# Mixer: every second sum of the two coefficient products moves from VectorE to GpSimd

## What was changed

For the odd chunks (`par` 1) the sum `w_pow + w_tmp` is issued by GpSimd right behind the chunk's two products, which it waits for, and announced on a semaphore of its own, `wp_ready`. For the even chunks it stays with VectorE and `w_ready`. TensorE, the loads of the coefficients and GpSimd's wait after the mixer count accordingly.

```diff
             def load_c_chunk(n, slot, first=False):
                 if not first:
-                    sp.wait_ge(S["w_ready"], n - STAGES + 1)
+                    sp.wait_ge(S["wp_ready" if slot % 2 else "w_ready"], (n - STAGES) // 2 + 1)
...
             def mix(g, par, first=False):
                 n = 2 * g + par
-                for ready in ("w_ready", "q1_ready", "q2_ready"):
+                for ready in ("q1_ready", "q2_ready"):
                     pe.wait_ge(S[ready], n + 1)
+                pe.wait_ge(S["wp_ready" if par else "w_ready"], g + 1)
...
-                    dve.wait_ge(S["w_mult"], n + 1)
-                    dve.wait_ge(S["wt_mult"], n + 1)
-                    V.tensor_tensor(w_pow[:, par], w_pow[:, par], w_tmp[:, par], ALU.add).then_inc(S["w_ready"], 1)
+                    if par == 0:
+                        dve.wait_ge(S["w_mult"], n + 1)
+                        dve.wait_ge(S["wt_mult"], n + 1)
+                        V.tensor_tensor(w_pow[:, par], w_pow[:, par], w_tmp[:, par], ALU.add).then_inc(S["w_ready"], 1)
                     piece_lo(n, k)
...
                                          gp[:, hs].unsqueeze(3).broadcast_to(sw), ALU.mult).then_inc(S[done], 1)
+                    if par:
+                        pool.wait_ge(S["w_mult"], n + 1)
+                        pool.wait_ge(S["wt_mult"], n + 1)
+                        Gp.tensor_tensor(w_pow[:, par], w_pow[:, par], w_tmp[:, par], ALU.add).then_inc(S["wp_ready"], 1)
...
-            pool.wait_ge(S["w_ready"], CHUNKS)
+            pool.wait_ge(S["w_ready"], CHUNKS // 2)
```

More of the change, by code:

```diff
@@ L210, in build @@
             "const_loaded ab_loaded c_loaded_0 c_loaded_1 c_loaded_2 c_loaded_3 w_loaded_0 w_loaded_1 w_loaded_2 w_loaded_3 table_step turns_ready table_sin logs_ready powers_ready table_ready gp_ready "
-            "q1_ready q2_ready w_mult wt_mult w_ready mixed h0_copied h0_stored_0 h0_stored_1 w_hi w_lo "
+            "q1_ready q2_ready w_mult wt_mult w_ready wp_ready mixed h0_copied h0_stored_0 h0_stored_1 w_hi w_lo "
             "h_loaded dq_masked dq_termed dq_sum ln_step var_ready rstd_ready xn_ready xt_pe xt_hi xt_lo "
```

## The computation

```python
A = jnp.exp(A_abslog + 1j * A_phase)
dtA = jnp.log(A)
Cc = C[..., 0] + 1j * C[..., 1]          # C is the image input x
Cc = Cc * (A - 1.0) / dtA
t = jnp.arange(L, dtype=jnp.float32)     # L = 1024
K = jnp.exp(dtA[:, :, None] * t)
K = jnp.einsum('chn,hnl->chl', Cc, K)
h = 2.0 * K.real                         # 32 images, 64 channels, 1024
```

## Baseline

| | before |
|---|---|
| median of 3 runs | 1136.9 us (1136.66 to 1137.02) |
| the profiled execution, its own time | 1136.7 us |
| span of its profile | 1134.9 us |
| PE, DVE, ACT, POOL busy over the span | 1046.3, 836.0, 513.5, 595.8 us |
| mixer, from the first matmul to the last (chain) | 32.6 to about 98 us |
| L1388 POOL, the two coefficient products | x32, 45.4 us, mean 1439 ns |
| L429 PE, half of the mixer's matmuls | x128, 41.3 us; idle before 36.3 us, after DVE L1016 |

### Its profile

The page is one execution under the profiler, slowest core; times in us unless marked ns, Lnnn a source line. Parts: engine busy times, 40 slices in busy tenths (PEclk is TensorE's granted clock), DMA queues, the critical chain, the costliest instruction groups (busy, mean ns, idle before and its releaser), DMA issues.

```text
span 1134.9 us, 21212 instructions
## 1 busy us (share of the span) xinstructions
PE 1046.3 (92%) x7392; PEld 559.4 (49%) x7392; DVE 836.0 (74%) x1607; ACT 513.5 (45%) x833; POOL 595.8 (52%) x518
## 2 busy tenths in 40 slices
PE   0894959999999999999999999999999985999998
PEld 0673435554555555454555555554555543455453
DVE  8997768777696868777686967777686747676765
ACT  6353556454636445454536455464536443222221
POOL 1673247374746547374746547374746544545441
PEclk9998889999999999999999999999999995999999
DMA  3586351423324143414224242423234076232201
GB/s 100 198 298 245 103 142 23 117 38 85 51 95 74 41 79 84 92 28 117 46 66 74 71 84 49 99 53 85 46 100 75 21 204 260 93 140 84 111 38 75
DMA packets 145436, 110.13 MB, mean 97 GB/s; under 512 B 112496, under 2 KB 131056, under 8 KB 145392
## 3 DMA queue, kind: packets, MB, share of 16 engines
q1 hardware_dynamic: 145392, 109.56, 35.6%
HBM read 51.85 MB, written 31.59 MB: 74 GB/s over the span
## 4 chain that ended last, share of the span: by engine, by line
PE 41%; DVE 24%; POOL 15%; issue 12%; ACT 4%; DMA 1%; SPq 1%; POOLq 0%; DVEq 0%; ACTq 0%
PE bank L451 22%; PE bank L644 13%; POOL s_work L1419 9%; POOL s_work L1428 4%; PE bank L442 4%; DVE s_work L1166 3%; DVE s_work L1011 3%; DVE s_weights L995 2%; POOL s_work L1423 2%; DVE s_work L1136 2%; ACT s_work L781 1%; DVE s_work L1143 1%; ACT s_work L799 1%; DVE s_work L1139 1%; SPq L314 1%
## 5 line engine op out<-in xcount | busy, mean ns | idle before, releaser
L451 PE MATMUL bank<-s_weights,s_work 128*128 128x512 f16 x3072 | 693.4, 381 | 5.9 <-DVE s_work L1024 5.6
L451 PEld LDWEIGHTS bank<-s_weights,s_work 128*128 128x128 f16 x3072 | 294.1, 98 | 340.8 <-DVE s_work L1024 6.4
L1419 POOL TENSOR_TENSOR s_work<-s_work 128x512 f32<-128x512 f32 x240 | 310.2, 1293 | 100.5 <-ACT s_work L799 88.3
L799 ACT ACTIVATE s_work<-s_work 128x512 f32<-128x512 uint16 x256 | 178.5, 716 | 131.2 <-POOL s_work L1419 75.3
L644 PE MATMUL bank<-s_weights 128*128 128x512 f16 x672 | 147.5, 379 | 0.0
L774 ACT ACTIVATE s_work<-s_work 128x512 f32<-128x512 f32 x64 | 40.4, 631 | 162.5 <-POOL s_work L1423 162.5
L1055 DVE SCALAR_TENSOR_TENSOR s_work<-bank,s_work 64x512 f16<-64x512 f32 x64 | 44.1, 689 | 84.9 <-ACT s_work L745 84.4
L644 PEld LDWEIGHTS bank<-s_weights 128*128 128x128 f16 x672 | 65.8, 98 | 76.1
L1423 POOL TENSOR_TENSOR s_work<-s_work 128x512 f32<-128x512 f32 x64 | 66.8, 1044 | 66.4 <-DVE s_work L1139 66.4
L1166 DVE TENSOR_SCALAR s_work<-s_work 128x512 uint16<-128x512 uint16 x256 | 93.6, 425 | 0.0
L1406 POOL TENSOR_TENSOR s_work<-s_work,s_eps 128x1 f32<-128x1 f32 x16 | 6.0, 375 | 163.1 <-DVE s_work L1034 163.1
(11 more groups left out here) (115 smaller groups left out, 1189.5 us busy)
## 6 DMA issues: line engine op xcount, KB each, us to landing
s_work<-h_scratch SPq DMA_DIRECT2D x48, 512.0 KB, 4.1
s_work<-s_work SPq DMA_DIRECT2D x384, 64.0 KB, 2.2
s_work<-in_w_t SPq DMA_DIRECT2D x32, 512.0 KB, 5.2
h_scratch<-s_work SPq DMA_DIRECT2D x32, 512.0 KB, 3.0
out_h<-s_work SPq DMA_DIRECT2D x16, 512.0 KB, 2.6
wf_scratch<-s_work SPq DMA_DIRECT2D x7, 896.0 KB, 6.1
s_weights<-wf_scratch SPq DMA_DIRECT2D x7, 896.0 KB, 9.2
s_work<-in_c_t SPq DMA_DIRECT2D x16, 128.0 KB, 4.0
```

The costliest lines, as they stand in the source:

```text
L451: last = nc.tensor.matmul(bank[:, :], x[:, xp, k], w(k, wp, half), start=(k == 0 and n == 0), stop=(k == KT - 1 and n == 2))
L799: nc.scalar.activation(dq_term[:, v % 2] if v else dq_w, dq_mask[:, v % 4], ACT.Copy, scale=dq_lut[:, v:v + 1]).then_inc(S["dq_termed"], 1)
L1419: Gp.tensor_tensor(dq_w, dq_w, dq_term[:, v % 2], ALU.add).then_inc(S["dq_sum"], 1)
```

## Timing with the edit

Change in run time: +0.34%.

| | before | after |
|---|---|---|
| median | 1136.37 us (1135.67 to 1137.02, 7 runs) | 1140.23 us (1139.18 to 1141.5, 7 runs) |
| ratio after/before | | 1.0034 (95% interval 1.0022 to 1.0045) |
| the profiled execution, its own time, span | 1136.7, 1134.9 us | 1140.74, 1138.9 us |

A forecast was written before the change was run, and what follows sets the result against it. The prediction took a ring of matmuls, GpSimd's products and sum to bound the changed mixer at 8.47 us per two chunks. Seven turns at 0.47 us gave 1136.9 + 3.3 = 1140.2 us, range 1138.5 to 1142.5.

The forecast's parts named there:

- VectorE is full and sets 4.00 us a chunk before: In the mixer of the kernel before, VectorE is busy 16.00 of 16.00 us, a period of 4.00 us a chunk.
- A ring of TensorE's matmuls, GpSimd's products in the freed buffer and the sum: Mixer: matmuls free a buffer, GpSimd's products take 3.02 us, sum, matmuls again; 8.00 us before, 8.47 us after for odd chunks.
- 0.24 us of slack: Mixer, kernel before: the only spare time in the 8.00 us, between products' end at 65.50 and the sum at 65.74.
- VectorE waits for this ring in the time that it saved: Mixer, changed kernel: VectorE, relieved of 0.69 us in every second chunk, idles while two chunks take 8.47 us.
- A slower sum on GpSimd as a risk: Mixer, odd chunks: GpSimd's add might exceed the attention stage's 1.27 us beside VectorE, making the loss nearer 5 us.
- A loss of 3.3 us, as seven pairs of chunks at 0.47 us each: Mixer, chunks 3 to 15: TensorE starts 0.47 us later in each of seven two-chunk turns, 3.3 us in all.
- nearly all of it reaches the end: After the mixer: the last chunk leads through copy, store and load to attention, so nearly all 3.3 us reaches the total.
- at most 0.2 us to be won in two chunks if GpSimd's sum is hidden: Mixer: VectorE is the true limit, GpSimd's add hides behind TensorE; seven turns give 1135.5 us; chance of faster 0.07.

## Looking back

### Why the prediction was right in its number and wrong in its cause

The main cause: GpSimd's new sum (1.27 us) holds up the VectorE operation that falls beside it, the low part of a weight piece, by 1.06 us in every second chunk: 2.26 us in place of 1.22, start to start 2.19 in place of 1.13. That is more than the 0.60 us that VectorE was relieved of, and with VectorE busy throughout two chunks take 8.45 us in place of 8.00. With the staged input of the odd chunks' low part replaced by a PSUM bank, so that it read only one input from SBUF, it took 1.22 us beside GpSimd's sum, two chunks took 7.67 us and the changed kernel 1134.42 us in place of 1140.23; the same edit in the kernel before left it as it was (ratio 0.9999, 0.9989 to 1.0009).

The Trainium skill states this, on the page "SBUF — State Buffer", in the section "Who interferes with whom": "A DVE instruction with two SBUF inputs contends with a GpSimd instruction that reads SBUF", and one with a single SBUF input outside the two-port modes does not. The trace agrees: 2.26 against 1.22 us for the low part, and for the powers, which read PSUM for one input, 2.34 to 2.35 us a pair whether GpSimd works beside them or not. The Trainium skill says in the section "SBUF: two separate sides" of that page that whichever starts first has the ports for the whole instruction while the other is blocked. The trace agrees there too: the two products of a chunk in the kernel before, begun 0.14 us into a low part, took 3.02 us, and 2.09 us without one.

Point by point:

- VectorE is full and sets 4.00 us a chunk before: right. With the odd chunks' low part reading PSUM in the kernel before, two of GpSimd's four products in two chunks became 0.93 us shorter together, and the kernel did not get faster.
- A ring of TensorE's matmuls, GpSimd's products in the freed buffer and the sum is almost as long as VectorE's work, with 0.24 us of slack: wrong. This is the step that failed. The 3.02 us of the two products were taken as their cost, but 0.93 us of it was waiting behind VectorE's low part. When the odd chunks' low part no longer blocked GpSimd, nor was blocked by it, this ring closed in 7.67 us in the changed kernel with GpSimd's sum in it, less than the 8.00 of before.
- VectorE waits for this ring in the time that it saved: wrong. It was busy 16.00 of 16.00 us in the changed kernel, 1.06 us of every 8.45 in a blocked operation. With two of eight matmuls left out of every odd chunk (0.87 us), the kernel took 1139.18 us and its last three pairs of chunks 8.28 to 8.29 us each, where the ring would have needed 7.58; VectorE was still full, and now the even chunk's low part was the blocked one (2.08 us).
- A slower sum on GpSimd as a risk: it took 1.27 us, as in the attention stage. The one that became slower was VectorE's operation.
- A loss of 3.3 us, as seven pairs of chunks at 0.47 us each: near by chance. The 0.47 came from a longer ring (8.47 us for two chunks), but 1.06 us of blocking less 0.60 us of saved work made the 8.45 us that was measured. The loss was 2.97 us in six pairs, the first of them longer than the rest, 0.68 us behind the last sum and 0.39 us in the last store, which was not forecast: in all 4.02 us at the start of the attention stage. That nearly all of it reaches the end was forecast rightly: the span grew by 4.0 us.
- On the other side, at most 0.2 us to be won in two chunks if GpSimd's sum is hidden: wrong by the same step. With the odd chunks' low part reading PSUM, two chunks take 0.33 us less than before.

### What to carry to other kernels

Moving an elementwise operation from VectorE to GpSimd can cost VectorE more time than it saves, where the moved operation then runs beside a VectorE operation that reads two tensors from SBUF (here 1.06 us lost against 0.60 saved). Before counting the gain, add up such operations of VectorE and all of GpSimd's that read SBUF as one row (here 8.06 of 8.45 us). A duration in a trace can hold waiting for the other engine: compare the same operation at a place where the other engine is idle (2.09 against 3.02 us, 1.21 against 2.26) before using it as a cost or building a ring from it. An engine that is busy all the time may be blocked part of it. Which operation is blocked depends on which of the two begins first, so a change elsewhere can move the blocking from one operation to another, as leaving out matmuls did.

### What was not expected of the hardware

- VectorE's operation is recorded as busy while it is blocked: 2.26 us in place of 1.22 with no idle time ahead of it, so the profile names no releaser.
- The blocking goes both ways, and who begins first runs on: the low part waited for GpSimd's sum in the changed kernel, while with matmuls left out, where a low part had begun earlier, the sum took 2.06 us in place of 1.27.
- The last store of the mixer took 3.02 us in the changed kernel and its variants and 2.62 to 2.63 in the two kernels with all sums on VectorE. What makes this 0.39 us was not tried.
